# Gated linear attention of a Perceiver block: tokens laid out query by query, scans cut into chunks, three quarters of the query products on GpSimd

## The diff under test

The linear attention, the feed-forward block and all between them now hold column q * 32 + t, the 32 steps of a query side by side. The input is loaded a second time in this order (`x_q`, 1 MB, over X, which is now also the output of the first norm), the attention's result is written with a stride, and the last addition ahead of the third norm writes the old order back with a stride; that norm's first matmul now waits for all four chunks of it. A scan of 2,048 columns becomes four of 512, and the products, the scans and the query products go chunk by chunk, all with contiguous operands. DVE does the product of the next chunk ahead of each scan, and the query product of the fourth chunk; GpSimd does the other three, as before. PE computes the decay's matmuls ahead of the query and output gate ones, the stacking DMAs go chunk by chunk as the parts are ready, and the copies of the keys move from DVE to ACT.

```diff
...
@@ -210,10 +210,10 @@
 
 
         NORMS = {
-            "norm1": (X, AT, AT, first_squares, ""),
+            "norm1": (X, X, X, first_squares, ""),
             "norm2": (X, slot(0), slot(1), slot(2), ""),
             "normo": (slot(6), slot(6), slot(7), slot(11), "head_"),
-            "norm3": (X, slot(0), slot(1), slot(2), ""),
+            "norm3": (AT, slot(0), slot(1), slot(2), ""),
             "norms": (slot(9), slot(9), slot(10), slot(11), ""),
         }
         ORDER = list(NORMS)
...
@@ -525,6 +525,10 @@
                 A.activation(p_sb[P_RING[NB * u + i]][0:rows, :].rearrange("p (a n) -> p a n", a=2),
                              ps[0:rows, 2 * par:2 * par + 2, :], ACT.Exp, scale=SCALE).then_inc(s["exp_done"], 1)
 
+        def by_time(buf):
+
+            return buf.rearrange("p (q t) -> p t q", t=B)
+
         def dve_gather(dve, j):
             dve.wait_ge(s["gather_ps"], 2 * j + 2)
             num, den = ps[:, 5, 2 * P:3 * P], ps[:, 5, 3 * P:4 * P]
@@ -535,7 +539,8 @@
             V.scalar_tensor_tensor(okay_b, den, SUM_HIGH, okay_a, ALU.is_le, ALU.mult).then_inc(s["sum_step"], 1)
             dve.wait_ge(s["sum_step"], 4 * j + 3)
             V.tensor_tensor(okay, okay, okay_b, ALU.mult).then_inc(s["sum_step"], 1)
-            V.tensor_tensor(AT[:, bass.ds(j * P, P)], num, recip, ALU.mult).then_inc(s["fin_out"], 1)
+            V.tensor_tensor(by_time(AT[:, :])[:, bass.ds(2 * j, 2), :], num.rearrange("p (u q) -> p u q", u=2),
+                            recip.rearrange("p (u q) -> p u q", u=2), ALU.mult).then_inc(s["fin_out"], 1)
             dve.wait_ge(s["sum_step"], 4 * j + 4)
             dve.wait_ge(s["fin_out"], j + 2)
 
...
@@ -661,17 +666,17 @@
         v_parts = [bf(9 * TOK), bf(9 * TOK + TOK // 2), bf(10 * TOK)]
         v_rest = slot(11)
 
-        v_stack = [bf(at)[0:6 * H, :] for at in (6 * TOK, 6 * TOK + TOK // 2, 13 * TOK, 13 * TOK + TOK // 2)]
-
-        def by_query(buf):
-
-            return buf.rearrange("p (b t) -> p t b", t=B)
-
-        def query_state(engine, v, c):
-
-            return engine.tensor_tensor(chunk(QS[v % 2], c).rearrange("p (t b) -> p t b", b=NQ),
-                                        chunk(slot(4), c).rearrange("p (t b) -> p t b", b=NQ),
-                                        by_query(slot(11 + v % 2))[:, 8 * c:8 * c + 8, :], ALU.mult)
+        v_stack = [bf(at)[0:6 * H, :] for at in range(12 * TOK, 14 * TOK, TOK // 2)]
+        states = [slot(6), slot(11)]
+
+        def v_target(a, c):
+
+            rows = arena[32 * a:32 * a + 32, 12 * TOK:14 * TOK].bitcast(BF16)
+            return rows.rearrange("p (k t) -> p k t", k=4)[:, :, c * CH:(c + 1) * CH]
+
+        def gla_count(v, c):
+
+            return NC * v + c + 1
 
         def gemm(pe, weight, src, banks, done, ready=None, free=None, c0=0, rows=P):
             for c in range(NC):
@@ -682,19 +687,14 @@
                 PE.matmul(ps[0:rows, banks + c, :], weight, chunk(src, c), start=True, stop=True)\
                     .then_inc(s[done], 1)
 
-        def summed(v, c):
-
-            return NC * v + (c + 1) % NC + 1
-
-        def pe_values_out(pe, v):
-
-            for c in range(NC):
-                if v == 0:
-                    pe.wait_ge(s["decay"], c + 1)
-                else:
-                    pe.wait_ge(s["kv"], NC * (v - 1) + c + 1)
-                PE.matmul(ps[:, c, :], spread[:, (v % 2) * P:(v % 2 + 1) * P], chunk(v_stack[v // 2], c),
-                          start=True, stop=True).then_inc(s["vv_ps"], 1)
+        def pe_values_out(pe, v, c):
+
+            if v == 0:
+                pe.wait_ge(s["decay"], c + 1)
+            else:
+                pe.wait_ge(s["kv"], gla_count(v - 1, c))
+            PE.matmul(ps[:, c, :], spread[:, (v % 2) * P:(v % 2 + 1) * P], chunk(v_stack[v // 2], c),
+                      start=True, stop=True).then_inc(s["vv_ps"], 1)
 
         def pe_head_sum(pe, v, c):
 
@@ -706,6 +706,29 @@
                 pe.wait_ge(s["og"], c + 1)
             PE.matmul(ps[:, 4 + c, :], w("head_sum")[:, v * P:(v + 1) * P], chunk(QS[v % 2], c),
                       start=(v == 0), stop=(v == D - 1)).then_inc(s["osum_ps"], 1)
+
+        def dve_kv(dve, v, c):
+
+            dve.wait_ge(s["vv_ps"], gla_count(v, c))
+            if v >= 2:
+                dve.wait_ge(s["scan"], gla_count(v - 2, c))
+            V.tensor_tensor(chunk(slot(9 + v % 2), c), ps[:, c, :], chunk(slot(5), c), ALU.mult).then_inc(s["kv"], 1)
+
+        def dve_scan(dve, v, c):
+
+            dve.wait_ge(s["kv"], gla_count(v, c))
+            if v >= 2:
+                dve.wait_ge(*((s["qs"], QS_POOL * (v - 2) + c + 1) if c < QS_POOL else (s["qs_dve"], v - 1)))
+            V.tensor_tensor_scan(chunk(states[v % 2], c), chunk(slot(7), c), chunk(slot(9 + v % 2), c), 0.0,
+                                 ALU.mult, ALU.add).then_inc(s["scan"], 1)
+
+        def query_state(queue, engine, v, c, done):
+
+            queue.wait_ge(s["scan"], gla_count(v, c))
+            if v >= 2:
+                queue.wait_ge(s["osum_ps"], gla_count(v - 2, c))
+            engine.tensor_tensor(chunk(QS[v % 2], c), chunk(slot(4), c), chunk(states[v % 2], c), ALU.mult)\
+                .then_inc(s[done], 1)
 
         hidden = lambda c: slot(4 + c % 2)
         gates = lambda k: slot(7)[:, (k % 4) * CH:(k % 4 + 1) * CH]
@@ -782,6 +805,7 @@
 
             for j in range(2):
                 turn_in(j)
+            sp.dma_start(X[:, :], x_q).then_inc(s["x_again"], 16)
             with sp.Fori(2, HALF - 2) as j:
                 turn_in(j)
             turn_in(HALF - 2, last=True)
@@ -791,11 +815,13 @@
                 with sp.Fori(0, B) as b:
                     g_load(sp, b)
 
-            sp.wait_ge(s["gla_step"], 2 + 3 * NC)
-            for k in range(4):
+            for c in range(NC):
                 for a in range(3):
-                    sp.dma_start(v_stack[k][32 * a:32 * a + 32, :], v_parts[a][32 * k:32 * k + 32, :])\
-                        .then_inc(s["v_stacked"], 16)
+                    if a == 0:
+                        sp.wait_ge(s["v_high"], c + 1)
+                    else:
+                        sp.wait_ge(s["gla_step"], 3 * c + 3 + a)
+                    sp.dma_start(v_target(a, c), chunk(v_parts[a], c)).then_inc(s["v_stacked"], 16)
             for c in range(NC):
                 sp.wait_ge(s["final"], c + 1)
                 sp.dma_start(out_t[:, c * CH:(c + 1) * CH], chunk(AT, c)).then_inc(s["out_done"], 16)
@@ -826,12 +852,10 @@
                 with pool.Fori(0, B) as b:
                     pool.wait_ge(s["g_q_sb"], b + 1)
                     g_q_blocks().then_inc(s["g_q"], 1)
+            pool.wait_ge(s["gq"], NC)
             for v in range(D):
                 for c in range(QS_POOL):
-                    pool.wait_ge(s["scan"], v + 1)
-                    if v >= 2:
-                        pool.wait_ge(s["osum_ps"], summed(v - 2, c))
-                    query_state(G, v, c).then_inc(s["qs"], 1)
+                    query_state(pool, G, v, c, "qs")
             for c in range(NC):
                 pool.wait_ge(s["x2"], c + 1)
                 G.tensor_tensor(chunk(X, c), chunk(X, c), chunk(slot(10), c), ALU.add).then_inc(s["x12"], 1)
@@ -904,20 +928,21 @@
             rms1_pe(pe)
 
             gemm(pe, w("g_wv"), slot(3), 4, "v_ps", ready=lambda c: (s["rms_ready"], c + 1))
-            gemm(pe, w("g_wq"), slot(3), 0, "gq_ps")
+            gemm(pe, w("g_wg1"), slot(3), 0, "g1_ps")
             gemm(pe, w("g_wk"), slot(3), 4, "gk_ps", ready=lambda c: (s["gla_step"], 3 + 3 * c))
-            gemm(pe, w("g_wg1"), slot(3), 0, "g1_ps", free="gq")
-            gemm(pe, w("g_wog"), slot(3), 4, "og_ps", free="gk")
             gemm(pe, w("g_wg2"), slot(2), 0, "g2_ps", ready="g1", free="g1")
+            gemm(pe, w("g_wq"), slot(3), 4, "gq_ps", free="gk")
             pe.wait_ge(s["v_stacked"], 16 * V_COPIES)
-            pe_values_out(pe, 0)
-            pe_values_out(pe, 1)
+            for c in range(NC):
+                pe_values_out(pe, 0, c)
+            gemm(pe, w("g_wog"), slot(3), 4, "og_ps", free="gq")
+            for c in range(NC):
+                pe_values_out(pe, 1, c)
             for v in range(D):
-                for c in (NC - 1, 0, 1):
+                for c in range(NC):
                     pe_head_sum(pe, v, c)
-                if v + 2 < D:
-                    pe_values_out(pe, v + 2)
-                pe_head_sum(pe, v, 2)
+                    if v + 2 < D:
+                        pe_values_out(pe, v + 2, c)
             norm_pe(pe, "normo", lambda c: pe.wait_ge(s["o"], c + 1))
             gemm(pe, w("g_wo"), slot(9), 4, "wo_ps", ready="gated")
             rms2_pe(pe)
@@ -943,7 +968,7 @@
                 pe.wait_ge(s["router_step"], 6)
                 PE.matmul(ps[:, 7, 0:1], w("w1s"), slot_sum, start=True, stop=True).then_inc(s["single_ps"], 1)
 
-            norm_pe(pe, "norm3", lambda c: pe.wait_ge(s["x3"], c + 1), between=slot_part)
```

(95 more changed lines are left out.)

## What the kernel has to compute

```python
# x: (32, 64, 128), ctx_768: (32, 1601, 96); 16 heads of 8
x1 = x + xattn(norm(x), ctx_768)           # softmax(q k^T) v over 1601 keys, per batch b
# "_gla" scans over axis 0 of x1 (T = 32 steps), for each of the 64 queries
def _gla(x, wq, wk, wv, wg1, bg1, wg2, bg2, wog, bog, wo):
    xb = jnp.swapaxes(x, 0, 1)                       # (64, 32, 128)
    q, k, v = [(xb @ w.T).reshape(B, T, H, dk) for w in (wq, wk, wv)]
    alpha = sigmoid((silu(xb @ wg1.T + bg1) @ wg2.T + bg2) / 16).reshape(B, T, H, dk)
    def step(S, qkva):
        q_t, k_t, v_t, a_t = qkva
        S = a_t[..., None] * S + k_t[..., :, None] * v_t[..., None, :]
        o_t = jnp.einsum('bhk,bhkv->bhv', q_t, S)
        return (S, o_t)
    S_final, oT = jax.lax.scan(step, S0, (qT, kT, vT, aT))
    o = layernorm_per_head(oT)
    return (o * silu(xb @ wog.T + bog)) @ wo.T
x2 = x1 + gla(rmsnorm(norm(x1)))
x3 = x1 + x2 + gated_ffn(rmsnorm(x2))
out = x3 + slot_router(norm(x3))
```

## Baseline

| | |
|---|---|
| time, median of 3 runs | 910.25 us |
| the profiled execution's own time | 908.06 us |
| its span | 906.3 us |
| PE busy | 808.5 us (89%) |
| DVE busy | 506.4 us (56%) |
| ACT busy | 492.7 us (54%) |
| GpSimd (POOL) busy | 91.7 us (10%) |

### One profiled run, no edit

One profiled execution on the slowest core, in us unless ns is written; L12 is line 12 of the kernel. 1 busy time (PEld: TensorE's weight loads), 2 busy tenths in 40 slices (PEclk: granted clock), 3 DMA queues, 4 the chain that ended last, 5 costly groups with the idle time before them and its releaser, 6 DMA issues.

```text
span 906.3 us, 35304 instructions
## 1 busy us (share of the span) xinstructions
PE 808.5 (89%) x15910; PEld 553.7 (61%) x15910; DVE 506.4 (56%) x812; ACT 492.7 (54%) x552; POOL 91.7 (10%) x70
## 2 busy tenths in 40 slices
PE   6899999999999999999999999698566779959977
PEld 3457577778778777778777778463122354447466
DVE  4875744654654554554554553274999463463573
ACT  1356677777777777777777778525000222332522
POOL 2000000000000000000000000000455220000000
PEclk9999999999999999999999999899778799988989
DMA  7373344454354364254354352003000000000001
GB/s 230 98 271 103 102 143 126 141 170 129 110 176 130 106 189 130 92 182 123 117 183 131 105 174 76 4 1 69 1 0 0 1 0 1 0 1 1 1 0 47
DMA packets 60751, 83.06 MB, mean 92 GB/s; under 512 B 6976, under 2 KB 56128, under 8 KB 60352
## 3 DMA queue, kind: packets, MB, share of 16 engines
q1 hardware_dynamic: 60608, 80.85, 28.5%
HBM read 25.73 MB, written 1.05 MB: 30 GB/s over the span
## 4 chain that ended last, share of the span: by engine, by line
PE 65%; DVE 19%; issue 4%; ACT 1%; DVEq 0%; ACTq 0%
PE PS L450 16%; PE PS L372 10%; PE PS L486 10%; PE PS L362 9%; DVE arena L1223 4%; DVE arena L1215 3%; PE PS L245 3%; PE PS L682 2%; PE PS L232 2%; PE PS L423 2%; PE PS L931 2%; PE PS L253 2%; PE PS L937 2%; PE PS L933 2%; DVE arena L382 1%
## 5 line engine op out<-in xcount | busy, mean ns | idle before, releaser
L525 ACT ACTIVATE arena<-PS 128x1024 f32<-128x1024 f32 (+1 forms) x416 | 402.5, 1021 | 149.8 <-PE PS L486 149.6
L450 PE MATMUL PS<-arena 128*32 128x128 f32 x6656 | 228.2, 273 | 3.5 <-issue 3.5
L450 PEld LDWEIGHTS PS<-arena 128*32 128x32 f32 x6656 | 187.7, 110 | 47.2 <-issue 39.3
L413 DVE COPY arena<-PS 128x512 f32<-128x512 f32 (+1 forms) x128 | 74.0, 589 | 163.0 <-PE PS L372 163.0
L486 PE MATMUL PS<-arena 64*128 64x128 f16 (+1 forms) x3328 | 131.1, 218 | 2.8 <-ACT arena L525 2.1
L486 PEld LDWEIGHTS PS<-arena 64*128 64x128 f16 (+1 forms) x3328 | 94.1, 95 | 46.2 <-issue 23.8
L362 PE MATMUL PS<-arena,WA 96*32 96x512 f32 (+1 forms) x1024 | 108.5, 520 | 10.2 <-DMA arena<-ctx_t 7.6
L372 PE MATMUL PS<-WA,arena 96*32 96x128 f32 (+1 forms) x3264 | 113.9, 276 | 2.7 <-issue 0.5
L372 PEld LDWEIGHTS PS<-WA,arena 96*32 96x32 f32 (+1 forms) x3264 | 83.7, 109 | 16.1 <-DVE k_parts L384 5.0
L430 POOL TENSOR_TENSOR arena<-arena,WA 128x512 f16<-128x512 f32 x32 | 33.3, 1041 | 511.4 <-PE PS L450 483.1
L382 DVE TENSOR_SCALAR arena<-PS,WA 128x512 f16<-128x512 f32 x64 | 40.5, 633 | 42.0 <-PE PS L362 41.8
(11 more groups left out here) (183 smaller groups left out, 736.8 us busy)
## 6 DMA issues: line engine op xcount, KB each, us to landing
arena<-ctx_t SPq DMA_DIRECT2D x32, 600.4 KB, 5.0
arena<-arena SPq DMA_DIRECT2D x140, 128.0 KB, 2.3
arena<-k_parts SPq DMA_DIRECT2D x128, 128.0 KB, 3.3
arena<-arena SPq DMA_DIRECT2D x64, 144.2 KB, 2.1
arena<-k_parts SPq DMA_DIRECT2D x64, 144.2 KB, 2.6
WB<-w_b SPq DMA_DIRECT2D x1, 3402.5 KB, 13.5
X<-x_t SPq DMA_DIRECT2D x1, 1024.0 KB, 8.9
out_t<-AT SPq DMA_DIRECT2D x4, 256.0 KB, 2.1
```

Source lines behind the costliest of these rows:

```text
L413: return V.tensor_copy(v_sb[u][0:rows, 4 * g:4 * g + n, :, 0:16], ps[0:rows, bank, 0:n * P].rearrange("p (n h m) -> p n h m", n=n, h=PAIRS))
L450: mm = PE.matmul(ps[32 * c:32 * c + 32, 4 + u, r * P:(r + 1) * P], v_sb[u][0:rows, i, h, :], p_sb[buf][0:rows, h * P:(h + 1) * P], start=( ...
L525: A.activation(p_sb[P_RING[NB * u + i]][0:rows, :].rearrange("p (a n) -> p a n", a=2), ps[0:rows, 2 * par:2 * par + 2, :], ACT.Exp, scale= ...
```

## Measured

The kernel now needs 1.1% less time.

The changed kernel takes 900.87 us (median of 4 runs, 900.05 to 902.87) against 911.24 us of the kernel before in the same comparison: a ratio of 0.9885 with a 95% interval of 0.9857 to 0.9913. The forecast was 889 us, with 896 as its upper end: the way was right, and the gain is 10.4 us where 21 were summed. The profiled execution took 900.05 us, its span is 898.3 us (before: 906.3).

The account below looks back on a forecast made before the run. DVE was taken to set the time where the change acts, with GpSimd and PE fitting beside it. Loop 12, start 6 and tail 5 us, less 1 and 1 of costs, gave 21 us saved: 889 us, range 883 to 896.

Parts of the forecast that it names:

- the loop: Eight value columns on DVE: contiguous products and scans in four parts give about 8.2 us a column, 1.5 less, 12 in eight.
- the forecast of 8.2 us for a column: DVE's time per value column after the change, from some 9.7 us, with GpSimd's three contiguous products fitting beside it.
- The rival that was named: Short scans with large fixed cost or slowed by GpSimd: 2.0 us, not 1.25; 24 us more, about 914; slower: 0.03.
- The start: Ahead of the loop: 20 matmuls instead of 24, earlier stacking DMAs; first product near 624 us, 6 us earlier.
- The tail: Last scan's end to the norm's first matmul, 7.2 us: one DVE product and one head sum remain, 5 us less.
- The reason given for the old tail: After the last scan: the 7.2 us arise because GpSimd starts three strided products only then.
- The costs: Strided last addition and norm waiting for all its chunks, about 1 us; second input load, 0 to 2 us.
- The second load of the input: Loading the input again, while PE has its keys stacked ahead, was to cost 0 to 2 us.

## Review

### Why the forecast gave twice the gain

**Main cause.** The forecast added up 21 us: 12 in the loop over the eight value columns, 6 ahead of it, 5 in the tail behind it, less 2 of costs. The step that failed was the loop's: "four scans of 512 columns should cost what one of 2,048 does", with GpSimd's products counted as work that fits beside DVE's and costs it nothing. Working by chunk put a GpSimd query product beside three of every four scans, and such a scan takes 1.92 us where a scan alone takes 1.21. That is 0.71 us in each of 24 scans, 17 us, and more than the 12 us that the loop was to gain. With GpSimd's products cut to one column, and nothing else changed, every scan took 1.22 us, a value column fell from 9.72 to 7.60 us, and the kernel took 882.9 us against 900.9. With all query products on DVE, which leaves nothing out, the scans were short as well.

**How the delay works.** In four cases DVE was the one that came second, and each time it lost the length of the overlap, less 0.13 to 0.15 us. The changed kernel: scan at 640.42, GpSimd busy to 641.27, overlap 0.85, delay 0.72. The changed kernel with GpSimd's products cut to 256 columns: overlap 0.31, delay 0.18. The kernel before: scan at 642.70, GpSimd busy to 643.40, overlap 0.70, delay 0.56. A DVE product of two SBUF operands in the tail: it began at 704.29, GpSimd was busy to 705.32, overlap 1.03, and it took 1.57 us in place of 0.69, 0.88 more. So DVE gets next to nothing done until GpSimd has finished. It goes the other way too. GpSimd's last product in the changed kernel began at 703.22, while a scan ran, and took 2.10 us in place of 1.27. In the kernel before, GpSimd's first product of each column began 0.05 us after DVE's query product and took 2.4 us in place of 1.52; cut to one column, it still took 1.04 in place of 0.18. The DVE products that read one operand from PSUM ran beside GpSimd at 0.66 us, undisturbed. The Trainium skill, "SBUF — State Buffer", section "Who interferes with whom", says that a DVE instruction with two SBUF inputs contends with a GpSimd instruction that reads SBUF, and that one with at most one SBUF input, outside DVE's 2-port modes, does not. By that rule, the traces agree on all three kinds: the scans and the product with two SBUF inputs are held up, the one with a PSUM input is not. The same page's summary calls the second one to issue fully blocked until the first finishes; the delays of DVE here are the overlap less about 0.14 us.

**Why it was not seen.** The kernel before had the loss as well, but only once in a column: its GpSimd products lay mostly beside the four products from PSUM, and only the end of the third reached into the scan, because the first had itself lost 0.9 us behind DVE's query product; without that loss the third would have ended at about 642.5, ahead of the scan at 642.70. Its first scan took 4.42 us and the second 4.98; the mean of 4.9 hid the first. The forecast took that mean as the price of the work. The price is 4.42: 4.9 less the wait. So the forecast of 8.2 us for a column was wrong twice: without GpSimd beside it a column takes 7.60, and the waits add 2.12, to 9.72.

**The rival that was named.** The forecast named scans "slowed by GpSimd at the same memory" as the way to a slower kernel, at 2.0 us a scan. That mechanism came, at 1.92 us in 24 of 32 scans, which is 16 us over the 1.25 forecast for each. About 5 of these were already in the price of the columns (8 times 0.6), and the kernel ended 12 us above the forecast. That left a gain, for the terms outside the loop were real. The rival's own sum has a slip: 889 and 24 are 913, not 914.

**The layout's own gain in the loop was right.** With GpSimd's products cut to one column in both kernels, a value column takes 9.11 us before the change and 7.60 after: 1.5 us less, as forecast, 12 in eight. The two kernels so cut take 905.1 and 882.9 us, 22.2 us apart. That this is near the 21 of the sum is in part luck: about 3 us of it are gains of the clock that the sum did not have (below).

**The start was right.** From the first matmul of the attention's weights to the loop's first product, 23.64 us became 17.66: 6.0 less, as forecast. Of these, 3.4 are the eight passes fewer (20.77 us became 17.33). All four traces of the new layout have 17.65 or 17.66. The product did not begin near 624 but at 627.62, because all of it began 3.7 us later.

**The tail was near.** 7.21 us became 2.94, 4.3 less where 5 were forecast; DVE's last product waited 0.88 us for GpSimd. The reason given for the old tail, three GpSimd products that start only then, was for the most part wrong: with these products cut to one column in the kernel before, its tail was still 6.36 us. Of that, 5.40 were the eight head sum passes, all behind DVE's last product, at a granted clock of 0.73. In the changed kernel only four passes are left at that place, and they took 1.98 us.

**The costs.** The third norm that waits for all chunks and the strided addition cost 1.3 us (56.76 to 58.02), where about 1 was forecast; 1.10 of it is PE's wait for the last addition. The second load of the input shows no stall that can be told apart: the changed kernel was 1.7 us behind before the load was issued at 129.8 us (119.97 against 118.26, the same copy), and 2.4 us behind at the end of the cross attention (579.74 against 577.34).

**Gains that were not forecast.** In the head norm, the 16 passes that spread the statistics took 3.72 us at a granted clock of 1.00, against 5.41 at 0.69 before. They took 3.72 in all four traces of the new layout and 5.41 in both of the old one. From the third norm's first matmul to the end the four traces of the new layout took 119.48 to 119.55 us, the two of the old one 120.93 and 120.67. The largest part of that is one group of 32 passes, 3.89 us against 4.86, at granted clocks of 0.96 and 0.76. The first gain, 1.7 us, and most of the second, 1.4 us, are time at the higher level of PE's clock. Which part of the change brings them was not tried.

**What stays open.** The 3.7 us ahead of the linear attention. Of these, 1.4 came in the eight passes of the cross attention's output weights: 6.68 us against 5.30, most of them at the lower level of PE's clock (granted 0.54 from 588.6 us, 0.68 before from 586.0), after PE had idled for 4.5 to 4.7 us. The kernel before with GpSimd's later products cut, which is the same up to this point, took 6.47 us for them, so this much comes without the change. It reached the linear attention at 609.30, the kernel before at 606.24, and the four traces of the new layout at 607.66, 608.09, 609.96 and 610.94. Chance and the change can't be told apart in so few traces. The stretches behind this point add up to 11.7 us less, and the medians of four runs each are 10.4 us apart, so an estimate of what the change costs ahead of it is 1.3 us.

### What the hardware showed that was not expected

The delay is a wait, not a sharing: a scan that starts 0.85 us before a GpSimd product ends takes 0.72 us longer, one that starts 0.31 us before takes 0.18 longer. It strikes whichever came second: GpSimd's last product took 2.10 us in place of 1.27 behind a scan, and a GpSimd product of a single column took 1.04 us in place of 0.18 behind a DVE product. So a GpSimd instruction with almost no work can look long in a profile, and the mean of a group, 1.82 us for the old query products of which most took 1.52, holds such waits as a scan's mean does.

Cutting a scan is cheap by itself: four scans of 512 columns alone take 4 x 1.21, or 4.84 us, against 4.42 for one of 2,048; and with the next instruction behind them beginning 1.13 us after the start (638.71 to 639.84), about 4.5 of that is seen.
